# Attention and gated FFN on eight cores: a streamed prologue in which score matmuls start early

### What does this kernel compute?

```python
def reference(x, w_gate, w_up, w_down):        # x: 8 x 2048 x 1024 f32
    xn = (x - mean(x)) / sqrt(var(x) + 1e-5)   # over the features
    logp = log_softmax(xn, axis=-1)
    p = exp(logp)
    kl = sum(p * logp, -1)[:, :, None] - einsum('bid,bjd->bij', p, logp)
    att = softmax(-kl, axis=-1) @ xn           # over j, 2048 keys
    g = xn @ (w_gate / 127).T                  # w_gate, w_up: 3072 x 1024, int32
    u = xn @ (w_up / 127).T
    ffn = (silu(g) * u) @ (w_down / 127).T     # w_down: 1024 x 3072, int32
    return x + att + ffn
```

### What was edited?

The prologue becomes one loop over tiles. In step k the statistics of tile k are made, its reciprocal standard deviation and -mean x rstd, and from these GpSimd writes the bf16 tokens and ScalarE takes exp straight from x; VectorE makes p of tile k-1. ScalarE evacuates the transposed xn of tiles 0 to 4, VectorE that of tiles 5 to 15. From step 4 on, two score units (one j tile x 512 rows i, 8 matmuls, one PSUM bank) are issued in each step, and eight in step 16: after it both of the first two groups of scores are done. The ones column is appended to the bf16 tokens, so that attention takes three matmuls of 342, 342 and 341 columns instead of 512, 512 and 1. The weights arrive already laid out and are cast by one DMA per matrix and block straight into SBUF. PSUM has one tensor; gate, up and down rotate over four units of two banks, so that the waits at the borders of the FFN's stages are other ones.

```diff
         @block.sync
+            sy.dma_start(out=xs(0), in_=x_r[:, 0, :]).then_inc(s_x[0], 16)
+            sy.dma_start(out=sb_id[:, :], in_=id_hbm[:, :]).then_inc(s_id, 16)
+            for t in range(1, NT):
+                sy.dma_start(out=xs(t), in_=x_r[:, t, :]).then_inc(s_x[t], 16)
...
         @block.gpsimd
+            for t in range(NT):
+                g.wait_ge(s_nmr, t + 1)
+                g.tensor_scalar(
+                    out=xtok_sl(t, 0, D), in0=xs(t),
+                    scalar1=st_rstd[:, t:t + 1], scalar2=st_nmr[:, t:t + 1],
+                    op0=ALU.mult, op1=ALU.add).then_inc(s_xnc, 1)
+            for b in range(NBLK):
+                o = (b % 2) * 8192
...
+                if b < 2:
+                    g.wait_ge(s_m1, len(UNITS))
+                else:
+                    g.wait_ge(s_m3, (b - 1) * NPASS)
+                g.dma_start(out=pT_gu[:, o:o + 4096],
+                            in_=wg_hbm[rows, :]).then_inc(s_gu[b % 2], 16)
+                g.dma_start(out=pT_gu[:, o + 4096:o + 8192],
+                            in_=wu_hbm[rows, :]).then_inc(s_gu[b % 2], 16)
...
         @block.tensor
-            for t in range(PRE):
-                transp_xn(t)
-                transp_p(t)
-            for t in range(PRE, NT):
-                transp_xn(t)
-            for p in range(4):
-                score_pair(0, p)
-            transp_p(12)
-            transp_p(13)
-            for p in range(4, 8):
-                score_pair(0, p)
-            transp_p(14)
-            transp_p(15)
-            attend(0)
-            for sg in range(1, NSG):
-                for p in range(NPAIR):
-                    score_pair(sg, p)
-                attend(sg)
+            for k in range(NT + 1):
+                if k < NT:
+                    transp_xn(k)          # waits for GpSimd's tile k
+                if k >= 1:
+                    transp_p(k - 1)
+                for _u in UNITS_AT.get(k, ()):
+                    score(n)
+                    n += 1
+            for sg in range(NSG):
+                for ii in range(sg * 4, sg * 4 + 4):
+                    attend(ii)
+                if sg < 2:
+                    for _j in range(NT):
+                        score(n)
+                        n += 1
...
+            def attend(ii):
...
+                    te.matmul(bank(bk, C3), lhsT, xtok_sl(j, 0, C3),
+                              start=st_, stop=sp_)
+                    te.matmul(bank(bk + 1, C3), lhsT, xtok_sl(j, C3, C3),
+                              start=st_, stop=sp_)
+                    ins = te.matmul(bank(bk + 2, C3 - 1), lhsT,
+                                    xtok_sl(j, 2 * C3, C3 - 1),
+                                    start=st_, stop=sp_)
...
+            def down(b, tt):
+                last = b * NPASS + NPASS
+                if tt == 0:
+                    te.wait_ge(s_wd[b % 2], (b // 2 + 1) * 16)
+                    te.wait_ge(s_hact, last - 1)
+                    te.wait_ge(s_silu, last - 1)
+                elif tt == 2:
+                    te.wait_ge(s_silu, last)
+                elif tt == 3:
+                    te.wait_ge(s_hact, last)
+                elif tt >= 4:
+                    te.wait_ge(s_acc, b * NT + tt - 3)
...
         @block.scalar
+            for k in range(NT + 2):
+                if k < NT:
+                    rstd(k)
+                late = len(UNITS_AT.get(k - 1, ()))
+                if late:
+                    evac_score(n)
+                    n += 1
+                if k < NT:
+                    exp_tile(k)
+                if 1 <= k <= NT:
+                    neg_lse(k - 1)
+                for _u in range(late - 1):
+                    evac_score(n)
+                    n += 1
+                if k < XNT_DVE:           # 5
+                    evac_xnT(k)
...
         @block.vector
+            for k in range(NT + 1):
+                if k < NT:
+                    stats(k)
+                if k >= 1:
+                    p_tok(k - 1)
+                if k < NT:
+                    neg_mean_rstd(k)
+                if k >= 1:
+                    evac_pT(k - 1)
+                if XNT_DVE <= k < NT:
+                    evac_xnT(k)
```

More of the change, by code:

```diff
@@ L19 @@
 NDC = D // 128
-NHC = H // 128
 HBLK = 4
-NBLK = NHC // HBLK
+NBLK = H // 128 // HBLK
+NPASS = HBLK * 2
 NSG = 4
-NPAIR = NT // 2
+XT = D + 2
+XNT_DVE = 5
+C3 = 342
 S127 = 1.0 / 127.0
@@ L27 @@
 EPS = 1e-5
-PRE = 12
+UNITS_AT = {
[6 rows of a table added]
+    16: [(j, 1) for j in range(8, 16)],
+}
+UNITS = [u for k in sorted(UNITS_AT) for u in UNITS_AT[k]]
+NEARLY = len(UNITS)
+UNITS += [(j, i) for i in (2, 3) for j in range(NT)]
+UNIT_NO = {u: n for n, u in enumerate(UNITS)}
 def build_nc():
@@ L56, in build_nc @@
         xnT = sb("xnT", [128, NDC * T], BF16)
-        arena = sb("arena", [128, 40960], BF16)
-        scr32 = sb("scr32", [128, 4096], F32)
+        pT_gu = sb("pT_gu", [128, NDC * T], BF16)
+        ex_hd = sb("ex_hd", [128, 2 * NT * 512], BF16)
+        xntok = sb("xntok", [128, NT * XT], BF16)
+        scr = sb("scr", [128, 2 * D], F32)
         ptile = sb("ptile", [128, 2 * D], BF16)
         sb_id = sb("sb_id", [128, 128], BF16)
-        ones_bf = sb("ones_bf", [128, 1], BF16)
         st_eps = sb("st_eps", [128, 1], F32)
         st_bn = sb("st_bn", [128, 24], F32)
-        st_mv2 = sb("st_mv2", [128, 2 * NT], F32)
+        st_mv = sb("st_mv", [128, 2 * NT], F32)
         st_lnv = sb("st_lnv", [128, NT], F32)
         st_rstd = sb("st_rstd", [128, NT], F32)
+        st_nmr = sb("st_nmr", [128, NT], F32)
         st_s = sb("st_s", [128, NT], F32)
[L68 to L72, removed]
+        st_rs = sb("st_rs", [128, NT], F32)
+        st_nls = sb("st_nls", [128, NT], F32)
         recd = sb("recd", [128, 2], F32)
[L74 to L77, removed]
+        ps = ctx.enter_context(nc.psum_tensor("ps", [128, 4096], F32))
+        ps_bf = ps[:, :].bitcast(BF16)
         s_id = sem("ident_in")
-        s_x = [sem("x_in%d" % q) for q in range(8)]
-        s_cast = sem("w_cast")
+        s_x = [sem("x_in%d" % t) for t in range(NT)]
         s_gu = [sem("gu_in%d" % b) for b in range(2)]
@@ L147, in xnT_sl, with pT_sl, ex_sl, xtok_sl @@
             return xnT[:, dc * T + t0: dc * T + t0 + n]
[L149 to L158, removed]
+        def pT_sl(dc, t0, n):
+            return pT_gu[:, dc * T + t0: dc * T + t0 + n]
+        def ex_sl(i, j, c0, n):
+            o = (i % 2) * NT * 512 + j * 512 + c0
+            return ex_hd[:, o:o + n]
+        def xtok_sl(t, c0, n):
+            return xntok[:, t * XT + c0: t * XT + c0 + n]
+        def wg_sl(b, dc, hcb):
+            o = (b % 2) * 8192 + dc * 512 + hcb * 128
+            return pT_gu[:, o:o + 128]
+        def wu_sl(b, dc, hcb):
+            o = (b % 2) * 8192 + 4096 + dc * 512 + hcb * 128
+            return pT_gu[:, o:o + 128]
+        def hact_sl(hcb, t0, n):
+            return ex_hd[:, hcb * T + t0: hcb * T + t0 + n]
+        def wd_sl(b, hcb, d0, n):
+            o = HBLK * T + (b % 2) * HBLK * D + hcb * D + d0
+            return ex_hd[:, o:o + n]
+        def e32_sl(t):
+            return scr[:, (t % 2) * D:(t % 2 + 1) * D]
+        def p_sl(t, c0, n):
+            o = (t % 2) * D + c0
+            return ptile[:, o:o + n]
+        def bank(k, n=512):
+            return ps[:, k * 512:k * 512 + n]
+        def unit2(u):
+            return ps[:, u * 1024:(u + 1) * 1024]
+        def att_bank(ii):
+            return 2 + 3 * (ii % 2)
+        def score_bank(n):
+            return (0, 1, 6, 7)[n % 4] if n < NEARLY else n % 2
+        def score_before(n):
+            return n - 4 if n < NEARLY + 2 else n - 2
+        def tr_xn_bank(t):
+            return (2 + t % 2) * 1024
+        def tr_p_bank(t):
+            return (4 + t % 2) * 1024
+        def wait_xnT(te, t):
+            te.wait_ge(s_xnTe, min(t + 1, XNT_DVE))
+            if t >= XNT_DVE:
+                te.wait_ge(s_xnTv, t + 1 - XNT_DVE)
         def dc_view(ap, t):
@@ L162, in dc_view, with tr_view @@
                 :, :, t * 128:(t + 1) * 128]
-        def ps_view(c0):
+        def tr_view(c0):
             return ps_bf[:, c0:c0 + 1024].rearrange(
                 "p (dc t) -> p dc t", dc=NDC)
[L168 to L190, removed]
@@ L192, in _ @@
         @block.sync
         def _(sy):
[L194 to L221, removed]
@@ L225, in _ @@
             sy.wait_ge(s_out, NT * 16)
+        @block.gpsimd
+        def _(g):
+            for t in range(NT):
[6 more added lines that the diff above has]
+                o = (b % 2) * 8192
+                rows = slice(b * 128, (b + 1) * 128)
+                if b < 2:
[6 more added lines that the diff above has]
+                            in_=wu_hbm[rows, :]).then_inc(s_gu[b % 2], 16)
+                if b < 2:
+                    g.wait_ge(s_att, NT)
+                else:
+                    g.wait_ge(s_m5, (b - 1) * NT)
```

(200 more changed lines are left out.)

295 lines of the change are left out of this document (62 added, 233 removed), and 6 rows, old and new, of the table UNITS_AT.

### What does the profiler show before the change?

The page is one execution under the profiler, slowest core; times in us unless marked ns, Lnnn a source line. Parts: engine busy times, 40 slices in busy tenths (PEclk is TensorE's granted clock), DMA queues, the critical chain, the costliest instruction groups (busy, mean ns, idle before and its releaser), DMA issues.

```text
span 837.9 us, 9306 instructions; the slowest of 8 cores (836.1 to 837.9 us)
## 1 busy us (share of the span) xinstructions
PE 754.7 (90%) x3840; PEld 353.4 (42%) x3840; DVE 258.6 (31%) x292; ACT 146.3 (17%) x212; POOL 12.7 (2%) x25
## 2 busy tenths in 40 slices
PE   0045999999999999999999999999999999999997
PEld 0034444444444444444444444444444444444443
DVE  4478112002002011115411551155114511451146
ACT  1876620210310300110011001100110011001100
POOL 6000000000000000000000000000000000000000
PEclk9975899999999999999999999999999999999999
DMA  8999999996000065824500340035003410000027
GB/s 227 244 107 102 119 108 104 121 101 77 1 1 1 1 88 76 103 36 74 71 8 1 66 74 12 1 67 73 12 1 61 71 20 1 0 2 0 1 109 293
DMA packets 82888, 55.16 MB, mean 66 GB/s; under 512 B 78160, under 2 KB 78160, under 8 KB 82272
## 3 DMA queue, kind: packets, MB, share of 16 engines
q0 software_dynamic: 2976, 27.30, 23.9%
q1 hardware_dynamic: 79872, 27.28, 17.2%
HBM read 46.17 MB, written 27.26 MB: 88 GB/s over the span
## 4 chain that ended last, share of the span: by engine, by line
PE 87%; DVE 4%; issue 3%; ACT 3%; DMA 2%; POOL 0%; DVEq 0%; ACTq 0%; POOLq 0%
PE ps L269 13%; PE ps L310 10%; PE ps L331 10%; PE ps L312 10%; PE ps L329 10%; PE ps L345 10%; PE ps L348 10%; PE ps L295 7%; PE ps L297 7%; DMA x_sb<-x 2%; ACT ps L435 1%; DVE scr L535 1%; DVE arena L546 1%; ACT scr L490 1%; DVE arena L541 1%
## 5 line engine op out<-in xcount | busy, mean ns | idle before, releaser
L345 PE MATMUL ps<-arena 128*128 128x512 bf16 x384 | 145.5, 379 | 8.5 <-ACT scr L490 4.3
L310 PE MATMUL ps<-xnT,arena 128*128 128x512 bf16 x384 | 145.5, 379 | 1.8 <-DVE x_sb L571 1.8
L329 PE MATMUL ps<-xnT,arena 128*128 128x512 bf16 x384 | 145.5, 379 | 0.0
L331 PE MATMUL ps<-xnT,arena 128*128 128x512 bf16 x384 | 145.5, 379 | 0.0
L312 PE MATMUL ps<-xnT,arena 128*128 128x512 bf16 x384 | 145.5, 379 | 0.0
L622 DVE TENSOR_TENSOR arena<-scr,ps 128x1024 bf16<-128x1024 f32 x48 | 58.6, 1221 | 281.5 <-ACT scr L490 281.5
L348 PE MATMUL ps<-arena 128*128 128x512 bf16 x384 | 145.5, 379 | 0.0
L629 DVE SCALAR_TENSOR_TENSOR x_sb<-ps,x_sb 128x1024 f32<-128x1024 f32 x96 | 117.6, 1225 | 50.7 <-PE ps L348 50.6
L490 ACT ACTIVATE scr<-ps 128x1024 f32<-128x1024 f32 x48 | 49.2, 1024 | 421.1 <-PE ps L331 421.1
L269 PE MATMUL ps<-arena,xnT 128*128 128x512 bf16 x512 | 113.3, 384 | 0.0
L295 PE MATMUL ps<-arena 128*128 128x512 bf16 x256 | 96.3, 376 | 5.7 <-ACT arena L421 4.5
(11 more groups left out here) (46 smaller groups left out, 311.3 us busy)
## 6 DMA issues: line engine op xcount, KB each, us to landing
x_sb<-x POOLq DMA_DIRECT2D x8, 1024.0 KB, 17.4
o<-x_sb SPq DMA_DIRECT2D x16, 512.0 KB, 2.8
wg_bf<-wg POOLq DMA_DIRECT2D x4, 1536.0 KB, 81.8
wu_bf<-wu POOLq DMA_DIRECT2D x4, 1536.0 KB, 95.6
wd_bf<-wd POOLq DMA_DIRECT2D x4, 1536.0 KB, 174.0
arena<-wg_bf SPq DMA_TRANSPOSE x48, 3.8
arena<-wu_bf SPq DMA_TRANSPOSE x48, 3.8
arena<-wd_bf SPq DMA_TRANSPOSE x24, 5.2
```

The source lines that it names most:

```text
L310: te.matmul(base[:, 0:512], lg, xnT_sl(dc, th * 1024, 512), start=st_, stop=sp_)
L329: te.matmul(base[:, 1024:1536], lu, xnT_sl(dc, th * 1024, 512), start=st_, stop=sp_)
L331: ins = te.matmul(base[:, 1536:2048], lu, xnT_sl(dc, th * 1024 + 512, 512), start=st_, stop=sp_)
L345: te.matmul(ps03[:, q5 * 1024: q5 * 1024 + 512], lh, wdT_sl(b2, hcb * 1024, 512), start=st_, stop=sp_)
```

### What were the times without the change?

| what | value |
|---|---|
| median of the runs | 839.57 us |
| the profiled execution: its own time | 839.4 us |
| its span, slowest core | 837.9 us |
| TensorE busy | 754.7 us, 90% of the span, 3840 matmuls |
| VectorE, ScalarE, GpSimd busy | 258.6, 146.3, 12.7 us |
| TensorE busy from 20 to 40, 40 to 60, 60 to 80 us | 1.01, 6.84, 12.02 us |
| granted TensorE clock in the same stretches | 1.00, 0.84, 0.50 |
| first score matmul, first attention matmul | about 87 us, 119.76 us |

### Faster or slower?

Run time went down by 4.3%.

The kernel after takes 803.99 us (median), the kernel before 839.57 us; the ratio is 0.957, with a 95% interval of 0.955 to 0.960. In some executions the cores of one die show a lower granted clock than the others and the time is several per cent longer, whichever kernel runs; ratios and times here are those of the other executions. In the profiled execution the span fell from 837.9 to 802.1 us.

What follows compares the result with a forecast made beforehand. It took TensorE to bound the kernel from the first attention matmul on, and VectorE's chain per tile before. 141 + 672 + 1.5 gave 814 us, put at 811 for clock and overlaps; range 790 to 829.

Steps and rivals of the forecast that it cites:

- Its sum, 814 us: Whole kernel: 141 us until the attention starts, 672 us after it, and 1.5 us from span to time.
- The 3 us between its sum and its 811: Whole kernel: 814 us lowered to 811 because PE may keep its clock and parts of the chain may overlap.
- 672 us forecast: From attention start: 718 us before, less a 27.7 us score group, 8.5 and 4.5 us of waits, and 5 us in attention.
- The forecast of 5 us for attention: Attention: without the short matmul a j tile takes 0.44 us instead of 0.46, saving 5 us over 256 steps.
- The 8.5 us that TensorE stood ahead of the down matmuls: FFN: the waits of the first down matmuls, 8.5 us, go.
- The 4.5 us of waits for the last exponentials: Attention: most of its waits for the last exponentials, 4.5 us, go.
- 141 us forecast: Prologue: tile 15's product at 121 us, 6 us for evacuations, last p and transposes, 14 us for eight last units.
- a closed chain per tile: Prologue: VectorE, GpSimd, TensorE's transposes, VectorE's evacuations and next statistics in turn, 7.5 us a tile, 7.8 later.
- the eleven late tiles: Prologue: 7.8 us a tile, with two VectorE evacuations of 0.69 us each from tile 5 on.
- The three first turns: Prologue: 7.5 us a tile, three times, after tile 1's product at about 13 us.
- From the last tile's product to the attention: Prologue's end: evacuations, last p and transposes add 6 us, the eight last score units 14 us.
- The forecast's strongest way to no gain: Prologue: GpSimd at 3 us a tile instead of 1.6, or slowing VectorE as much, adds 22 us: 834 us, within 2%.

### Why was the prediction right, and where its sum was off?

The prediction was 811 us, with 790 to 829 as its range; the time is 803.99. Its sum, 814 us, was 10 us too long, 9 of them in the time until the attention starts. The 3 us between its sum and its 811 were an allowance for a clock that holds and for overlaps, without a term behind it; both came in part, and the 3 us themselves were a guess.

**The main cause of the gain.** A score unit is 8 matmuls for one tile of j and 512 rows i, 1.73 us of TensorE. 24 of the 32 units of the first two groups now run inside the prologue's steps, one step per tile, where TensorE otherwise waits. With these units moved behind the tiles and nothing else changed, the kernel took 853.0 us instead of 804.0, and was 1.7% slower than the kernel before. So the early scores are worth 49 us, more than the whole gain of 35.6: 41.5 are the units' own time, and about 5 came because the transposes ran slower without them (eight in 1.01 to 1.06 us instead of 0.61). Without them the streamed prologue itself is slower than the old one: it would have two groups of scores done at 181.6 us, against 119.8 + 27.7 = 147.5 us before. That loss of 34 us, less the 20 us gained from the attention on, is the 14 us by which that kernel was behind the one before (853.02 against 838.87).

**From the attention on: 672 us forecast, 670.1 measured.** 718.1 us before, less 27.7 for the group of scores that moved ahead, less 20.3. The 20.3 are in the traces 9.4 in the FFN (from its first gate matmul to the end, 511.4 us before and 502.0 after) and 10.9 in attention and scores. The forecast of 5 us for attention in three matmuls of 342, 342 and 341 columns instead of 512, 512 and 1 was right: with the old shape put back the kernel took 808.8 us, 4.8 more. The 8.5 us that TensorE stood ahead of the down matmuls went to 0.8, nearly as forecast. With the wait for the last silu and product put back, in a harsher form than before, the kernel took 826.1 us, 22.1 more; how much of the 9.4 us is this wait alone was not measured. The 4.5 us of waits for the last exponentials went to nothing. A wait of 1.8 us ahead of the first gate matmul, which the forecast left out, is gone too; that is most of the 2 us by which this part was forecast too long. TensorE never waits for a weight load in either trace from the attention on, so the new way of the weights into SBUF shows in no term there. What it did ahead of the attention was not tested: VectorE waited 10.2 us for x before and 3.7 after.

**Until the attention starts: 141 us forecast, 132.0 measured.** The step in words was that a closed chain per tile sets the pace: VectorE's small product (-mean x rstd), GpSimd's tokens, TensorE's transposes, VectorE's evacuations, statistics, p, and the next product. That is what the runs show. With the statistics taken out of the chain and done while VectorE waits, the time fell to 783.4 us, with a step of 5.24 us instead of 6.74, and the 1.50 us between are the statistics' own. What was off is the size of the turn. For the eleven late tiles 7.8 us was forecast; the turn without disturbance took 6.74, the mean 7.07. By its terms:

| piece of the turn | forecast | measured, us |
|---|---|---|
| statistics | 1.7 | 1.50 |
| reciprocal, p, until the next product starts | 1.3 | 0.99 |
| two evacuations | 1.4 | 1.21 |
| transposes | what is left of 7.8: 1.8 | 1.16 |
| GpSimd's tokens, with the handovers to and from it | 1.6 | 1.88 |

VectorE's pieces came out shorter because the start of one of its instructions overlaps the end of another (copies of 0.69 us follow each other at 0.61). The transposes, which the forecast put between 1 us at the upper clock and 2 at the rows' pace, took eight in 0.61 us at a granted clock of 1.00. Only GpSimd went the other way. Four of the eleven turns were longer, and two of them by much: 8.9 us, where the first two score units took 6.1 us for 15 matmuls (3.4 us in a later step) and TensorE, which works in order, had them ahead of the next transposes; and 7.5 us, with the granted clock at 0.50 as its transposes ran. The eleven turns were 8 us shorter in sum than forecast. The three first turns were 2 us shorter: 7.5 us forecast, 6.7 to 6.8 measured. Here the forecast does not follow from its own terms, which give 5.3 us with one evacuation and 1 to 2 us of transposes, 6.3 to 7.3 in all. From the last tile's product to the attention it was 20.8 us, 20 forecast.

**The forecast's strongest way to no gain did not come.** It was GpSimd with 3 us a tile, or slowing VectorE beside it. GpSimd took 1.19 us each time. In the kernel after VectorE is idle meanwhile; in the variant with the statistics moved ahead they run beside GpSimd, and their two halves took 0.69 and 0.68 us, as without it.

**Two choices of the change cost time.** GpSimd for the tokens and VectorE for the later evacuations of xn are both in the closed chain. The tokens stand in it whoever makes them, and by GpSimd they take longer: with the tokens made by VectorE the kernel took 796.2 us, against 804.0. The evacuation of transposed xn stands in it only if VectorE does it behind that of p: with all of them on ScalarE the kernel took 796.8 us. A step is shorter by 0.45 us in the first case and by 0.72 in the second, which acts on eleven steps only; in all that was 7.8 and 7.2 us. The two together were not tried.

The Trainium skill, in the GPSIMD Engine Reference under "Key points", holds that for elementwise work VectorE is about twice as fast. Here the same operation of 128x1024 took 1.19 us on GpSimd and 0.81 on VectorE, a ratio of 1.5. From the product to the transposes it was 1.88 us by GpSimd and 1.43 by VectorE; nearly all of the 0.45 us between is the operation itself, and the handovers were about the same (0.68 and 0.62 us, the first with GpSimd's spans, which the profile gives roughly). The same section of the Trainium skill says that GpSimd shares its SBUF interfaces with VectorE, with contention for VectorE instructions with two SBUF inputs or in a 2-port mode. The statistics beside it read one SBUF tensor, and kept their time; no run here put an instruction with two SBUF inputs beside GpSimd's tokens.

### What carries over to other kernels?

In a loop over tiles that passes through several engines, follow one tile's handover around until it comes back to where it started, and add the starts up: that sum is the step, even where no engine is busy more than two thirds of it (TensorE 13.4 and VectorE 10.8 of 20 us here). Work then counts by whether it stands in that ring and not by which engine has time. Moving work to an idle engine shortens the step where the piece leaves the ring by it (an evacuation from VectorE to ScalarE, 0.72 us less a step), and lengthens it where the piece stays in the ring and takes longer there (the tokens on GpSimd instead of VectorE, 0.45 us more). Putting independent work of the next tile where an engine waits shortens the step by all of that work (the statistics, 1.50 us). The waits in the ring are in turn the place for long, independent work such as the score matmuls, which was worth 49 us here, more than the whole gain of the change.

### What did the runs show of the hardware that was not expected?

- With TensorE made to wait ahead of each of the six down stages, all six stops were 2.7 us long, and three of them cost 1.5 to 1.7 us more behind them: there the granted clock was 0.60 to 0.66 over the next 4 us, behind the other three 1.00. Behind the 1.4 us stops of the kernel before it was 1.00 (384.6 to 388.6 us and 467.8 to 471 us). What decides it among stops of equal length stays open.
- With only transposes to do, TensorE took 1.01 to 1.06 us for eight of them although the granted clock of the stretch (80 to 100 us in the kernel with all score units behind the tiles) is recorded as 1.00; with score units between them eight took 0.61, also at 1.00. The first score units of the kernel after were slow at a recorded 1.00 too (38.3 to 44.4 us). The granted clock recorded for a stretch in which TensorE was mostly idle before is thus not the pace of its matmuls.
- In the late step shown, the handover from VectorE to GpSimd took 0.33 us from the start of a 0.16 us instruction, and the one from GpSimd to TensorE 0.35 us from GpSimd's end.
